# A gated attention and expert kernel with maxima and exponentials taken over pairs of PSUM banks

**Profile.** One profiled execution on the slowest core, in us unless ns is written; L12 is line 12 of the kernel. 1 busy time (PEld: TensorE's weight loads), 2 busy tenths in 40 slices (PEclk: granted clock), 3 DMA queues, 4 the chain that ended last, 5 costly groups with the idle time before them and its releaser, 6 DMA issues. The chain is left out here.

```text
span 4474.7 us, 87781 instructions
## 1 busy us (share of the span) xinstructions
PE 4082.6 (91%) x30693; PEld 1736.8 (39%) x30693; DVE 3527.4 (79%) x7733; ACT 2661.6 (59%) x5523; POOL 1646.9 (37%) x2168
## 2 busy tenths in 40 slices
PE   5999999999999999999999999999999993988881
PEld 2333333333333333333333333333333322777771
DVE  6888888898989898989898989898989753444442
ACT  1666666666666676767576666666666570545440
POOL 1122323232323242423232323232323222788883
PEclk7999999999999999999999999999999996999996
DMA  4233434343434343434343434343434345888988
GB/s 132 69 93 86 123 87 121 88 120 85 122 84 123 86 119 90 114 95 114 95 114 95 111 87 118 88 121 87 120 87 120 101 119 179 151 150 150 150 149 253
DMA packets 353211, 514.12 MB, mean 115 GB/s; under 512 B 84628, under 2 KB 190724, under 8 KB 352832
## 3 DMA queue, kind: packets, MB, share of 16 engines
q1 hardware_dynamic: 258192, 378.10, 31.6%
q0 software_dynamic: 87728, 115.39, 14.2%
q10 hardware_dynamic: 6912, 15.67, 1.1%
HBM read 288.49 MB, written 201.27 MB: 109 GB/s over the span
## 5 line engine op out<-in xcount | busy, mean ns | idle before, releaser
L808 ACT ACTIVATE prob<-ring 128x512 f32<-128x512 f32 (+3 forms) x4352 | 2119.9, 565 | 966.6 <-PE ring L593 956.5
L1011 DVE TENSOR_REDUCE pmx<-ring 128x1 f32<-128x512 f32 (+1 forms) x3328 | 1982.2, 659 | 143.6 <-PE ring L675 129.3
L593 PE MATMUL ring<-stacks 64*128 64x512 bf16 (+1 forms) x8704 | 1247.0, 365 | 52.8 <-issue 32.2
L617 PE MATMUL outs<-prob,vt 128*32 128x512 f32 x8704 | 1083.5, 570 | 14.3 <-POOL prob L1215 13.5
L593 PEld LDWEIGHTS ring<-stacks 64*128 64x128 bf16 (+1 forms) x8704 | 323.3, 95 | 1108.3 <-issue 549.8
L675 PE MATMUL ring<-stacks 64*128 64x512 bf16 x3072 | 623.7, 385 | 16.1 <-DVE pmx L1011 7.1
L1285 POOL TENSOR_TENSOR split<-rest,split 128x512 bf16<-128x512 f32 (+1 forms) x224 | 218.4, 975 | 916.0 <-DVE split L1105 913.8
L1731 POOL DMA_INDIRECT scratch_sums<-e_yo,e_tok x320 | 495.9, 1550 | 116.8 <-issue 89.0
L1011 DVE TENSOR_REDUCE mc<-ring 128x1 f32<-128x128 f32 (+3 forms) x1024 | 428.5, 480 | 53.5 <-PE ring L700 52.7
L1703 DVE TENSOR_SCALAR e_yo<-e_py,e_wcol 128x256 f32<-128x256 f32 x320 | 140.1, 479 | 286.2 <-DMA scratch_sums<-e_yo,e_tok 286.2
L1215 POOL TENSOR_SCALAR_AFFINE_SELECT prob<-prob 128x512 f32<-128x512 f32 x256 | 166.4, 650 | 470.5 <-ACT prob L808 468.7
(11 more groups left out here) (168 smaller groups left out, 3688.3 us busy)
## 6 DMA issues: line engine op xcount, KB each, us to landing
stacks<-scratch_parts SPq DMA_DIRECT2D x1512, 64.0 KB, 3.4
stacks<-scratch_parts SPq DMA_DIRECT2D x756, 68.1 KB, 2.7
scratch_parts<-split SPq DMA_DIRECT2D x64, 768.0 KB, 3.8
e_xin<-scratch_slots SPq DMA_DIRECT2D x160, 289.0 KB, 3.5
scratch_parts<-split SPq DMA_DIRECT2D x32, 816.8 KB, 4.4
num<-oc POOLq DMA_DIRECT2D x256, 64.0 KB
den<-scratch_inverses POOLq DMA_DIRECT2D x63, 256.0 KB, 6.5
ct<-in_ctx_t_dram SPq DMA_DIRECT2D x16, 800.5 KB, 4.5
```

Of the source, the lines that this page charges most:

```text
L593: mm = eng.matmul(dst[0:m, q0:T], kst[g][step][on, pair, k0:k0 + m], qst[g][step][on, pair, qc + q0:qc + T], start=step == 0, stop=step == 1)
L617: mm = eng.matmul(po[32 * j:32 * j + 32, q0:T], vt[ch][0:m, VW * vi + VE * hl:VW * vi + VE * hl + 32], prob[0:m, n % 2, j, q0:T], start=kt ...
L808: eng.activation(prob[0:m, n % 2, j, q0:T], pm[0:m, PLANS[part.kind].bank[i], q0:T], ACT.Exp, scale=SCALE).then_inc(exped.sem, 1)
L1011: eng.tensor_reduce(dst, src, AX.X, ALU.max).then_inc(free_of(part, it, side), 1)
```

**Starting point.**

| | before |
|---|---|
| time, median of 3 (lowest to highest) | 4501.08 us (4496.84 to 4510.6) |
| profiled execution, span | 4474.7 us |
| TensorE matmul busy | 4082.6 us (91%) |
| VectorE busy | 3527.4 us (79%) |
| ScalarE busy | 2661.6 us (59%) |
| GpSimd busy | 1646.9 us (37%) |

**Reference program.**

```python
# x (16, 512, 256), ctx_512 (16, 1601, 128); H = 16 heads of D = 16; E = 32 experts, top 4
q, k, v = _heads(x @ Wq + bq), _heads(x @ Wk + bk), _heads(x @ Wv + bv)
att = where(causal, einsum('bhqd,bhkd->bhqk', q, k) * scale, -inf)
y = einsum('bhqk,bhkd->bhqd', softmax(att), v)
qc, kc, vc = _heads(x @ Wcq + bcq), _heads(ctx @ Wck + bck), _heads(ctx @ Wcv + bcv)
y = y + einsum('bhqk,bhkd->bhqd', softmax(einsum('bhqd,bhkd->bhqk', qc, kc) * scale), vc)
attention = y @ Wp + bp
x = x + tanh(g_xattn) * attention(layernorm(x), ctx_512)
x = x + tanh(g_ffn) * experts(layernorm(x))     # top 4 of 32 experts by capacity, and a shared one
```

**Modification.** Two neighbouring banks are claimed together for the scores of a pair of heads and for a paired item, the pair whose latest claim is oldest. One exponential and one maximum go over both banks. The "own" maxima of four query tiles become three items of whole 128x128 blocks ("diagonal", "last", "middle"). `prob` becomes five buffers of one pair each, where it had two of two pairs. The mask is made by pair. The values leave PSUM by a copy on ScalarE, and their biases go once through the output projection into `bpt`. In part M the table `SUMS_AT` says -1 in three slots, whose predecessor's weighted sum is then made in the next slot, behind another; in F and L this is the rule away from group ends. The tables that place the items are new. Some small buffers share room (`ys`, `sel`, `zero`).

```diff
-RB = 7
-LOADS, LATE, CONSTS = 4 + 2 + 4 + 2, 5 + 1, 19
+RB, PB = 7, 5
+LOADS, LATE, CONSTS = 4 + 2 + 4 + 2, 5 + 1, 18
@@ max_items
-    out = [("own", g, pair, qt) for pair in range(2) for qt in range(NQ)]
-    costs = [0.7 + 0.3 * qt for pair in range(2) for qt in range(NQ)]
+    out = [("own", g, pair, blocks) for pair in range(2) for blocks in OWN]   # diagonal, last, middle
+    costs = [1.4, 1.1, 1.1] * 2
...
@@ tables: PLACED, MAXIMA and SUMS_AT all new; of SUMS_AT:
 SUMS_AT = (
-    0, 1, 3, 3, 0, 2, 3, 2, 3, 2, 1, 3, 3, 2, 3, 3, 3, 3, 3, 3, 3, 2, 3, 1, 1, 3, 1, 3, 3, 3, 3, 1, 2, 3,
-    3, 1, 3, 3, 3, 3, 2, 3, 3, 3, 2, 1, 1, 2, 2, 3, 3, 3, 3, 1, 3, 3, 1, 2, 3, 3, 1, 3, 2, 1, 2, 3, 3, 3,
+    3, 3, 2, 3, 3, 2, 3, 2, 3, 1, 1, 3, 3, 2, 3, 3, 3, 3, -1, 2, 2, 3, 3, 3, 3, -1, 1, 3, 1, 1, 3, 3, 3, 1,
+    3, 1, 3, 1, 3, 3, 3, 3, 3, 2, 2, 0, 0, 3, 3, -1, 2, 3, 3, 1, 3, 2, 1, 3, 3, 3, 1, 3, 3, 1, 2, 2, 3, 1,
 )
...
-def sums_at(kind, n):
-    return SUMS_AT[n] if kind == "M" else 3
+def due_sums(kind):
+
+    out, waiting = {}, []
+    for n in range(SLOTS):
+        if n or kind != "F":
+            waiting.append(n - 1)
+        _, _, what, kt = slot_of((n - 1) % SLOTS)
+        ends = kt == (NCT if what == "cross" else NQ) - 1
+        at = SUMS_AT[n] if kind == "M" else (3 if ends or len(waiting) == 2 else -1)
+        if waiting and (at >= 0 or ends or len(waiting) == 2 or n == SLOTS - 1):
+            out[n, max(at, 0)] = waiting
+            waiting = []
+    return out
...
@@ class Plan
-        def claim(what):
+        self.age = [a - max(aged) - 1 for a in aged]
+
+        def claim(whats):
             nonlocal n
-            k = n % RB
-            self.bank[what], self.turn[what], self.before[what] = k, self.uses[k], self.last[k]
+            size = len(whats)
+            lo = min(range(RB - size + 1), key=lambda k: (max(self.age[k:k + size]), sum(self.age[k:k + size])))
+            for i, what in enumerate(whats):
+                self.bank[what], self.before[what] = lo + i, self.last[lo + i]
+                self.age[lo + i] = n
             n += 1
-            return k
+            return range(lo, lo + size)
...
-        prob = sb("prob", [128, 2, 4, 512])
+        prob = sb("prob", [128, PB, 2, 512])
...
+        def prob_of(part, n, pair):
+
+            return prob[:, (2 * SLOTS * (B if part.kind == "X" else part.b) + 2 * n + pair) % PB, :, :]
...
@@ TensorE, item "own"
-                    g, pair, qt = it[1:4]
-                    n = 128 * (qt + 1)
+                    g, pair, blocks = it[1:4]
                     pe.wait_ge(stacked[g], part, load_no(part, it))
                     dsts = [take(part, it, side) for side in range(2)]
-                    for side in range(2):
-                        on = slice(64 * side, 64 * side + PR)
-                        eng.matmul(dsts[side][:, 0:n], qst[g][0][on, pair, T + 128 * qt:T + n], kst[g][0][on, pair, 0:n],
-                                   start=True, stop=False)
-                    for half in range(2):
+                    runs_of = {"diagonal": [(qt, qt, 1) for qt in range(NQ)], "last": [(3, 0, 3)], "middle": [(1, 0, 1), (2, 0, 2)]}[blocks]
+                    at = 0
+                    for qt, k0, nk in runs_of:
                         for side in range(2):
-                            on = slice(64 * side, 64 * side + 64)
-                            mm = eng.matmul(dsts[side][:, n - 128 + 64 * half:n], identb[on, 64 - 64 * half:192 - 64 * half], maskb[on, 0:128 - 64 * half],
-                                            start=False, stop=half == 1)
-                            if half:
-                                mm.then_inc(ring.sem, 1)
+                            on = slice(64 * side, 64 * side + PR)
+                            mm = eng.matmul(dsts[side][:, 128 * at:128 * (at + nk)], qst[g][0][on, pair, T + 128 * qt:T + 128 * qt + 128],
+                                            kst[g][0][on, pair, 128 * k0:128 * (k0 + nk)], start=blocks != "diagonal" or at == 0,
+                                            stop=blocks != "diagonal")
+                        at += nk
+                    if blocks == "diagonal":
+                        for half in range(2):
+                            for side in range(2):
+                                on = slice(64 * side, 64 * side + 64)
+                                mm = eng.matmul(dsts[side].rearrange("p (q c) -> p q c", q=NQ)[:, :, 64 * half:128],
+                                                identb[on, 64 - 64 * half:192 - 64 * half],
+                                                maskb[on, 0:128 - 64 * half].unsqueeze(1).broadcast_to([64, NQ, 128 - 64 * half]),
+                                                start=False, stop=half == 1)
+                    mm.then_inc(ring.sem, 1)
...
@@ ScalarE, exps
-                for p in range(2):
-                    i, j = 4 * n + 2 * pair + p, 2 * pair + p
-                    act.wait_ge(scored, part, i + 1)
-                    act.wait_ge(summed, part, n - 1)
-                    eng.activation(prob[0:m, n % 2, j, q0:T], pm[0:m, PLANS[part.kind].bank[i], q0:T], ACT.Exp, scale=SCALE).then_inc(exped.sem, 1)
+                act.wait_ge(scored, part, 2 * n + pair + 1)
+                act.wait_ge(summed, part, (2 * n + pair - PB) // 2 + 1)
+                eng.activation(prob_of(part, n, pair)[0:m, :, q0:T], both_of(part, 2 * n + pair)[0:m, :, q0:T], ACT.Exp,
+                               scale=SCALE).then_inc(exped.sem, 1)
...
@@ ScalarE, item "value" (new there; its 34 additions a batch on VectorE are gone)
+                    eng.copy(vt[ch][0:n, VW * k0:VW * (k0 + nk)].rearrange("p (k h e) -> p k h e", h=8, e=VE)[:, :, :, 0:D],
+                             pm[0:n, bank_of(part, it), 0:128 * nk].rearrange("p (k h d) -> p k h d", h=8, d=D)
+                             ).then_inc(free_of(part, it), 1)
...
@@ VectorE, maxima
-                    for side in range(2):
-                        full(dve, part, it, side)
-                        src, at = pm[:, bank_of(part, it, side), :], 2 * side + pair
...
-                        eng.tensor_reduce(dst, src, AX.X, ALU.max).then_inc(free_of(part, it, side), 1)
+                    pair, src = it[2], both_of(part, it)
+                    full(dve, part, it)
+                    dve.wait_ge(whole, part, PLANS[part.kind].wholes[it])
+                    if what == "cross":
+                        dst = tops[:, pair:pair + 3:2, 0, it[3], it[4]:it[4] + 1]
...
+                    eng.tensor_reduce(dst, src, AX.X, ALU.max).then_inc(free_of(part, it), 1)
...
@@ GpSimd, mask
-                    pool.wait_ge(exped, part, 4 * n + 4)
-                    eng.affine_select(out=prob[:, n % 2, :, q0:q0 + 128], in_=prob[:, n % 2, :, q0:q0 + 128],
-                                      compare_op=ALU.is_ge, fill=0.0, base=0, pattern=[[0, 4], [1, 128]],
-                                      channel_multiplier=-1).then_inc(masked.sem, 1)
+                    for pair in range(2):
+                        pool.wait_ge(exped, part, 2 * n + pair + 1)
+                        here = prob_of(part, n, pair)[:, :, q0:q0 + 128]
+                        eng.affine_select(out=here, in_=here, compare_op=ALU.is_ge, fill=0.0, base=0, pattern=[[0, 2], [1, 128]],
+                                          channel_multiplier=-1).then_inc(masked.sem, 1)
```

More of the change, by code:

```diff
@@ L118, in shape_of @@
     return 128, 128 * kt, NCT + kt, 128 * kt
+OWN = ("diagonal", "last", "middle")
 def max_items(g):
-    out = [("own", g, pair, qt) for pair in range(2) for qt in range(NQ)]
-    costs = [0.7 + 0.3 * qt for pair in range(2) for qt in range(NQ)]
+    out = [("own", g, pair, blocks) for pair in range(2) for blocks in OWN]
+    costs = [1.4, 1.1, 1.1] * 2
     for pair in range(2):
@@ L258, in plan @@
             out[hi + 1].append(("shift", g))
-    first = {2 * n + p // 2 for n in range(SLOTS) for p in (0, 2) if sums_at(kind, n) == p}
+    first = {2 * n + p // 2 for n, p in due_sums(kind) if p % 2 == 0}
     return [sorted(here, key=lambda it: (it[0] in WHOLE_ARRAY) != (n in first)) for n, here in enumerate(out)]
-def sums_at(kind, n):
-    return SUMS_AT[n] if kind == "M" else 3
+def due_sums(kind):
[10 more added lines that the diff above has]
+    return out
@@ L269, with done_sums @@
+def done_sums(kind, n):
+    return [m for (at, p), slots in due_sums(kind).items() if at == n for m in slots]
+PAIRED = ("own", "cross", "rest")
 BANKS = {"trans": 1, "split": 1, "value": 1, "own": 2, "cross": 2, "rest": 2, "shift": 1, "outproj": 1, "router": 1,
-         "hidden": 2, "shared": 1, "rank": 1, "spread": 2, "table": 1}
+         "hidden": 2, "shared": 1, "rank": 1, "spread": 2, "table": 1, "biases": 1}
 PLACES = (((0, 2), (11, 16)), ((2, 5), (16, 21)), ((5, 8), (21, 27)), ((8, 11), (27, 32)))
@@ L291, in __init__, with tell @@
+        def tell(what, k, by):
+            self.uses[by] += 1
```

(139 more changed lines are left out.)

130 lines of the change are left out of this document (71 added, 59 removed), and 8 rows, old and new, of the table MAXIMA.

**Estimate beforehand.** The prediction took TensorE to bound the attention, busy 968.85 us from 1000 to 2000 us. Its terms, 58 + 10 + 15 - 8 = 75 us, took 4501 to about 4426 us, with a range of 4355 to 4495.

**Effect.** New time over old: 1.0153, so slower.

The kernel became slower: 4570.79 us (4567.14 to 4578.57, 4 runs) against 4503.2 us, a ratio of 1.0153 with a 95% interval of 1.0135 to 1.0171. The profiled execution's span is 4567.7 us, 93.0 us more than before. Of these 93, some 25 belong to the execution that was profiled before: it took 4474.7 us, 28 under its median, at a mean granted TensorE clock over the span of 0.965, where the timed executions of the kernel before that ran beside the experiments had 0.957 to 0.964. The profiled execution after (4567.7 us, clock 0.958) is near its median. So a difference of a few us between parts of these two traces is not sure; between the changed kernels it is surer.

A forecast was written before the change was run, and what follows sets the result against it.

The forecast's parts named there:

- the work of VectorE falls: VectorE in the attention: paired maxima make it shorter, some 45 us less in 1000, own maxima included.
- I estimated 1.14 us for a paired maximum: VectorE's maxima: a pair takes 1.14 us instead of 1.23.
- where I had put 90: ScalarE's paired exponentials: about 90 ns saved in each, with ScalarE staying near 0.65 busy.
- I take 17 us a millisecond as recovered: TensorE's weight loads waiting for maxima and exponentials: 17 us a millisecond recovered, some 58 us over 3400 us.
- The own maxima's products in fewer, longer matmuls: TensorE's own products: same columns in fewer, longer matmuls, about 1 us a batch saved, 10 in all.
- I charge 8 us: PSUM banks: two come free together after about 1 us, not one after 0.5, in seven banks; 8 us lost.
- The rival that the prediction named: TensorE waits for later bank release, 5 ns in each of 30693 matmuls; about 4575 us, slower by over 0.3%: 0.11.
- Doubled sums: TensorE's adjoining weighted sums: each saves a drain of roughly 0.2 us, some 15 us in all.
- the values' move to ScalarE: VectorE's value additions, 23.6 us for contexts alone, become five ScalarE copies a half; ScalarE stays near 0.65.

**Why the prediction was wrong.**

The prediction was 4426 us, 75 less than before, and the kernel took 4571, 68 more by the runs beside it. The main cause of the outcome is the claim of two neighbouring banks, which one instruction over a pair needs as this kernel writes it. With exponentials and maxima made bank by bank, the kernel took 4593.2 us when banks were still claimed as neighbours and 4494.6 when they were claimed singly in turn: 99 us for the claim alone. One instruction in place of two, its later release included, gives back 4593.2 - 4570.8 = 22 us of that, so pairing costs 76 us net.

How the claim costs this is only in part seen. TensorE stands more often before a bank that is still being read: with everything else equal, its weight loads waited 183 us a millisecond for exponentials and maxima with neighbours claimed, and 119 with banks in turn, and most of the difference was waiting for exponentials. The assignment of banks in a middle batch, worked out from the kernels' own rules, shows what differs. Claimed in turn of seven, each of its 574 bank uses comes after exactly six others. Claimed as neighbours with the oldest pair first, 234 come after five or fewer, 246 after six, and 94 after seven to eleven: of seven banks in a row three pairs fit, and the seventh bank lies idle meanwhile. The nearest earlier use does not differ: taken by whole claims, leaving out the banks claimed together with it, the newer bank of a claim comes back after only four others in 184 of 310 claims with neighbours and in 180 of 310 in turn. What differs by that count is the partner: with neighbours it too comes back after four in 94 of these claims, and in turn in none. That the uneven distance is the mechanism is argued from this count and these waits; that the claim costs 99 us is shown. VectorE's own idle time ahead of its maxima, which rose from 37.5 to 116.8 us a millisecond, is no sign of the claim: with either claim it was about 90.

Point by point:

- That the work of VectorE falls, was right: from 885 to 820 us a millisecond. I estimated 1.14 us for a paired maximum; it takes 1.186 us of the engine (1219 ns each), so a pair saves 50 ns and not 90, and a paired exponential saves 2 x 526.5 - 995 = 58 ns where I had put 90.
- "I take 17 us a millisecond as recovered", 58 us in all, failed in its sign in the changed kernel: TensorE's idle time rose from 31 to 48 us a millisecond. With the pairing undone and banks claimed in turn, and everything else as changed, the middle batches took 224.0 us where they had taken 225.8, 26 us less in all.
- The own maxima's products in fewer, longer matmuls were to save about 1 us a batch. As far as busy time shows, this holds: by the traces they kept TensorE busy 11.6 us in a middle batch before and 10.2 after, with 192 matmuls and then 144. The total of 10 us that I gave is less than 1 us for each of 16 batches makes.
- "I charge 8 us" for seven banks of which pairs must adjoin is the term that failed worst. It was priced as a later release: two banks free after about 1 us. Making and releasing by bank gained nothing (exponentials: 4574.5 us; maxima: 4597.9; both: 4593.2, against 4570.8 for pairs), though each such run also pays for the second instruction. The loss is in which banks may be claimed, 99 us. The rival that the prediction named, three pairs at most in flight and about 4575 us, went the way of the outcome, at a chance of 0.11. That its time is so near is luck: its 5 ns a matmul had no source, and it left out the losses of the doubled sums and of the values.
- Doubled sums, the weighted sums of two slots made in a row, were to save 15 us, about 0.2 us at each. The saving at each is there: 16 matmuls in a row take 1.92 us where two bursts of 1.07 would take 2.14. But in the first and last batch, where every second slot is doubled, five buffers of exponentials do not hold two slots that wait and the one being filled. ScalarE waited 56.5 us for sums in the first batch, and with single sums in those two batches the kernel took 4533.5 us: they cost 37 us. In the middle batches, with three doublings where a table puts them, they pay: without them a batch took 1.3 us more, twice the 0.2 us at each.
- The prediction counted the values' move to ScalarE as free, and asked only how busy ScalarE is. Ahead of the first batch ScalarE also issues DMAs, 36 in some 21 us and 16 more in 13 us, and its copies stood behind them; TensorE waited 18.2 us. With VectorE making those copies the kernel took 4550.2 us, 20.5 less; 15 of these lie ahead of the first batch, the rest in the last batch, where nothing was changed. The bias product that came with the move costs another 3 us ahead of the first batch.

The Trainium skill ("Perfetto Trace Analysis", Matmuls) says that independent groups of matmuls should rotate through different banks so that emptying one overlaps the next; all kernels here do so, and the traces add that the order of the rotation counts: 119 us a millisecond of bank waits in turn and 183 with neighbours. The Trainium skill ("Perfetto Trace Analysis", Optimizing Scalar/DVE Operations) also says that larger operations improve throughput if the engine is saturated, and that breaking instructions up may help where the engine is not; here the first half fits VectorE, which was 82% busy: with its maxima split the kernel took 27 us more; the second half was not borne out for ScalarE, which at 64% busy gained nothing from being split (4574.5 against 4570.8 us).

What stays open: the three losses (76, 37 and 20 us) were not undone together. The last two were, and did add. The first two overlap: the last batch took 228.3 us as changed, 207.7 with single sums, and 209.6 with its doubled sums kept but the pairing undone, so either gives back most of the same 23 us. The first batch stays 9 us above before with single sums; that this is the claim, which took 15 us in that batch (201.1 against 185.9 us), is likely and was not isolated, nor was the part of the new tables.

**What to carry to other kernels.**

Before two PSUM banks are joined for one wide instruction, work out after how many other banks each bank comes round again: the instructions saved 22 us here and the claim of neighbours cost 99. A buffer count must be checked against the least favourable stretch of a schedule, the first and last pass above all, and not against the average one. When work moves to another engine, read that engine's whole instruction stream where it lands, DMA issues included, and not its busy share.

**What the runs showed of the hardware.**

One instruction over two banks costs little less than two over one. For VectorE's maximum it is 1219 ns for 1024 columns and 679 for 512, for ScalarE's exponential 1023 and 604. By a straight line through the two sizes, an estimate, the fixed parts are 139 and 185 ns, and about two thirds of them are hidden when instructions follow each other (50 and 58 ns saved for a pair). Sixteen matmuls of the weighted sums in a row took 1.92 us, and two bursts of eight 1.07 us each. DMA issues on ScalarE took about 0.6 us each of its own instruction stream (30 in 18.11 us), and with them ahead of its copies ScalarE computed nothing for 33 us.
